# Splitting the experts' weights by casting and accumulating DMAs in a gated attention and mixture-of-experts kernel

**Profile.** The page is one execution under the profiler, slowest core; times in us unless marked ns, Lnnn a source line. Parts: engine busy times, 40 slices in busy tenths (PEclk is TensorE's granted clock), DMA queues, the critical chain, the costliest instruction groups (busy, mean ns, idle before and its releaser), DMA issues.

```text
span 762.6 us, 13699 instructions
## 1 busy us (share of the span) xinstructions
PE 566.6 (74%) x4082; PEld 402.3 (53%) x4136; DVE 509.1 (67%) x1194; ACT 291.2 (38%) x625; POOL 308.4 (40%) x263
## 2 busy tenths in 40 slices
PE   4767676685998675996755625378999999999981
PEld 3654233342665443573532424267777878777760
DVE  4797788465753899279889685954565656555650
ACT  2665665278443221312332221304443344434430
POOL 2254632113110387737534260522444544554441
PEclk9968555598999795997955855558999999999996
DMA  8500000000000042213321023140322232222314
GB/s 271 188 19 39 1 0 0 1 0 1 1 0 1 0 138 83 77 62 110 114 79 55 2 73 96 55 139 19 52 48 43 43 47 50 42 46 45 49 24 130
DMA packets 33045, 42.81 MB, mean 56 GB/s; under 512 B 5382, under 2 KB 29162, under 8 KB 32971
## 3 DMA queue, kind: packets, MB, share of 16 engines
q1 hardware_dynamic: 25515, 31.90, 12.7%
q0 software_dynamic: 7488, 10.39, 8.4%
HBM read 32.88 MB, written 11.47 MB: 58 GB/s over the span
## 4 chain that ended last, share of the span: by engine, by line
PE 47%; DVE 23%; issue 8%; DVEq 6%; ACT 6%; POOL 3%; DMA 3%; SPq 1%; POOLq 1%; ACTq 1%
PE ps L2252 14%; PE ps L2260 7%; PE ps L1790 7%; PE ps L2262 5%; DVE acc L1432 3%; PE ps L2037 3%; DVE stats L1194 3%; PE ps L1977 2%; PE ps L1992 2%; DVE acc L1423 2%; ACT EWS L951 2%; DVE acc L1202 1%; POOL res L639 1%; DMA res<-in_x_dram 1%; PE ps L1973 1%
## 5 line engine op out<-in xcount | busy, mean ns | idle before, releaser
L2252 PE MATMUL ps<-xT,EWS 128*128 128x128 bf16 x1872 | 158.9, 223 | 5.7 <-DVE xT L1701 4.4
L2252 PEld LDWEIGHTS ps<-xT,EWS 128*128 x1872 | 132.3, 100 | 43.0 <-issue 8.1
L1173 ACT ACTIVATE hid<-ps,expert_b 128x128 f32<-128x128 f32 x312 | 84.6, 382 | 109.6 <-PE ps L2252 109.5
L800 POOL DMA_INDIRECT sum_rows<-rows_out,dst_now x39 | 68.1, 1746 | 115.1 <-DVE src_now L1711 92.8
L2260 PE MATMUL ps<-EWS,hid 128*128 x263 | 99.9, 383 | 1.9 <-DVE hid L1720 1.6
L2262 PE MATMUL ps<-EWS,hid 128*128 x312 | 85.3, 274 | 4.0 <-issue 1.4
L1701 DVE COPY xT<-ps 128x512 bf16<-128x512 bf16 x39 | 16.5, 423 | 79.3 <-PE ps L2236 79.3
L791 POOL DMA_INDIRECT rows_in<-split_rows,src_now x39 | 41.6, 1066 | 34.3 <-DVE src_now L1711 23.6
L670 POOL TENSOR_SCALAR EWS<-EWS 128x1024 bf16<-128x1024 f32 x16 | 17.8, 1112 | 86.3 <-ACT EWS L965 79.3
L611 POOL TENSOR_SCALAR rstd<-moments 128x4 f32<-128x4 f32 x28 | 6.8, 242 | 110.0 <-DVEq L1198 109.7
L1432 DVE SCALAR_TENSOR_TENSOR acc<-acc,rstd,beta_s 128x256 f32<-128x256 f32 x48 | 49.3, 1086 | 1.1 <-issue 0.3
(11 more groups left out here) (276 smaller groups left out, 1199.2 us busy)
## 6 DMA issues: line engine op xcount, KB each, us to landing
stage_in<-in_L_ffn_W_dram SPq DMA_DIRECT2D x32, 512.0 KB, 3.3
res<-in_x_dram SPq DMA_DIRECT2D x4, 512.0 KB, 8.7
split_rows<-EWS SPq DMA_DIRECT2D x4, 512.0 KB, 4.9
sum_rows<-res SPq DMA_DIRECT2D x4, 512.0 KB, 4.0
EWS<-in_L_ffn_w_dram SPq DMA_DIRECT2D x1, 1024.0 KB, 9.8
stage_in<-in_L_ffn_w_dram SPq DMA_DIRECT2D x1, 1024.0 KB, 11.8
rows_in<-split_rows,src_now POOLq DMA_INDIRECT x39, 2.9
sum_rows<-rows_out,dst_now POOLq DMA_INDIRECT x39, 3.8
```

The costliest lines, as they stand in the source:

```text
L800: pool.indirect_dma_start(out=sum_rows, out_offset=bass.IndirectOffsetOnAxis(ap=dst_now[:, u:u + 1], axis=0), in_=rows_out[:, u, :], in_of ...
L1173: last = act.activation(hid[:, v, m * P:(m + 1) * P], bank(2 + 2 * v + m // 4)[:, (m % 4) * P:(m % 4 + 1) * P], ACT.Gelu_apprx_tanh, bias= ...
L2252: last = pe.matmul(dst, lhsT, rhs, start=(n == 0), stop=(n == len(terms) - 1))
```

**Timings so far.**

- median of 3 runs: 764.32 us (762.46 to 764.39)
- profiled execution: 764.41 us, span 762.6 us
- granted TensorE clock, mean: 0.815
- busy: TensorE / VectorE / GpSimd / ScalarE: 566.6 / 509.1 / 308.4 / 291.2 us
- 265 to 330 us: VectorE / GpSimd busy: 47.86 / 50.15 us
- 395 to 440 us: VectorE / GpSimd busy: 36.79 / 16.67 us
- 440 to 760 us: TensorE busy: 255.68 us
- software DMA queue: 10.39 MB, 8.4% of 16 engines
- hardware DMA queue: 31.90 MB, 12.7% of 16 engines

**Reference program.**

```python
x = x + tanh(g_xattn[0]) * cross_attention(layernorm(x), ctx)       # 77 context rows
x = x + tanh(g_ffn[0])  * bit_ffn(layernorm(x))                     # 256 -> 1024 -> 256, ternary weights
x = x + tanh(g_xattn[1]) * decoder_block(layernorm(x), ctx)         # causal attention, attention to ctx, ffn
x = x + tanh(g_ffn[1])  * moe(x)                                    # 8 experts, the best 2 of a row

def bit_ffn(x):
    h = gelu(bitlinear(layernorm(x) * g1 + c1, w1, b1))
    return bitlinear(layernorm(h) * g2 + c2, w2, b2)                # rows rounded to 8 bits, weights to -1, 0, 1

def decoder_block(x, ctx):
    norm = layernorm(causal_attention(x) + x)
    norm2 = layernorm(attention(norm's queries, ctx) + norm)
    ff = leaky_relu(norm2 @ W1 + b1, 0.2) @ W2 + b2
    return relu(layernorm(ff + norm2))

for e in range(8):                                                  # moe
    output += (gelu(x @ W1[e] + b1[e]) @ W2[e] + b2[e]) * combine_w[..., e]
```

**Modification.** The high halves are written by DMAs issued from GpSimd that read the float32 weights in HBM and cast them. ScalarE then copies each high half, negated, into the place of the low half, and a second DMA reads the same weights again and adds them there. The loads into the two buffers and the subtractions go. The bias `b2` of the quantised feed-forward and the bias `f2b` of the decoder block's are added by accumulating DMAs between SBUF places instead of GpSimd additions. The row loop's second product moves behind the next row's transposes, and `finish`, which takes the second product's result onto the stream, to the end of a row's work on VectorE. The bank ring of the last batch's turn follows on the first attention's, with its semaphores.

```diff
-            def split_block(n, e, k):
-                hi, lo = block_parts(e, k)
-                pool.wait_ge(block_high, EBLK * (n - EARLY) + k + 1)
-                pool.tensor_tensor(lo, block_in_buffer(k), hi, ALU.subtract).then_inc(block_split, 1)
-            def split_alone(first, end):
...
-                    pool.tensor_copy(hi, block_in_buffer(k))
-                    pool.drain()
-                    pool.tensor_tensor(lo, block_in_buffer(k), hi, ALU.subtract).then_inc(block_split, 1)
+            def load_high(n):
+                for k in range(EBLK):
+                    pool.dma_start(out=block_parts(ORDER[n], k)[0], in_=block_source(ORDER[n], k)).then_inc(high_in[high_set(n)], 16)
+            def load_low(first, end):
                 for at in range(first, end):
+                    n, k = at // EBLK, at % EBLK
+                    pool.wait_ge(block_negated, at + 1)
+                    pool.dma_start(out=block_parts(ORDER[n], k)[1], in_=block_source(ORDER[n], k),
+                                   accum_op=ALU.add).then_inc(low_in, 16)
...
             def a_add_b2(g):
                 pool.wait_ge(a_centred, g + 1)
-                pool.tensor_tensor(r, r, rows4(b2_s), ALU.add).then_inc(a_b2, 1)
+                pool.dma_start(out=res[:, G * g:G * (g + 1), :], in_=rows4(b2_s), accum_op=ALU.add
+                               ).then_inc(a_b2, 16)
...
             def add_bias(b, g):
                 pool.wait_ge(d_nT, GB * b + g + 1)
-                pool.tensor_tensor(a, a, rows4(f2b_s[:]), ALU.add).then_inc(d_bias, 1)
+                pool.dma_start(out=acc[:, b, g, :, :], in_=rows4(f2b_s[:]), accum_op=ALU.add).then_inc(d_bias[g], 16)
...
-                        pool.wait_ge(f_fin, NT)
-                        split_alone(0, 5)
                     if last_turn:
-                        split_late(0, 2)
+                        pool.wait_ge(c_acc, TB * B)
+                        for n in range(EARLY, E - 1):
+                            load_high(n)
                         d_rsqrt(y, 0, 1)
-                        split_late(2, 3)
                         add_bias(y, 0)
                         d_rsqrt(y, 1, 1)
-                        split_late(3, 4)
                         add_bias(y, 1)
+                        load_low(EARLY * EBLK, EARLY * EBLK + 2)
                     else:
+                        pool.wait_ge(f_fin, NT)
+                        for n in range(3):
+                            load_high(n)
                         for g in range(GB):
                             d_rsqrt(y, g, 1)
-                        split_alone(5, 8)
+                        for n in range(3, EARLY):
+                            load_high(n)
                         for g in range(GB):
                             add_bias(y, g)
-                        split_alone(8, 13)
+                        load_low(0, 8)
...
-            for k in range(EBLK):
-                split_block(E - 1, ORDER[E - 1], k)
+            load_high(E - 1)
+            load_low((E - 1) * EBLK, E * EBLK)
...
+            def negate(first, end):
+                for at in range(first, end):
+                    n, k = at // EBLK, at % EBLK
+                    high, low = block_parts(ORDER[n], k)
+                    act.wait_ge(high_in[high_set(n)], 16 * EBLK * len(HIGH_SETS[high_set(n)]))
+                    act.activation(low, high, ACT.Copy, scale=-1.0).then_inc(block_negated, 1)
...
+            NEGATED = (0, 4, 8, 12, 15, 18, EARLY * EBLK)
...
                         d_high(y, 1)
+                    if i >= 2:
+                        negate(NEGATED[i - 2], NEGATED[i - 1])
...
             def finish(t):
                 dve.wait_ge(f_y, t + 1)
+                if t == 0:
+                    dve.wait_ge(a_b2, 16 * NG)
...
                 dve.scalar_tensor_tensor(v, v, rstd2[:, t:t + 1], ln2_b_s, ALU.mult, ALU.add)
-                if 2 <= t < TB:
-                    finish(t - 2)
...
                     centre(t + 1)
+                if 2 <= t < TB:
+                    finish(t - 2)
...
             def second_layer(t):
+                if 2 <= t < TB:
+                    pe.wait_ge(f_fin, t - 1)
...
                 transposes(t)
-                second_layer(t)
+                if t:
+                    second_layer(t - 1)
+            second_layer(TB - 1)
...
-            pe.wait_ge(block_split, E * EBLK)
+            pe.wait_ge(low_in, 16 * EBLK * E)
```

More of the change, by code:

```diff
@@ L126, in block_parts, with block_source @@
             return tuple(expert_w2(e)[:, m:m + HC // 2, part, :] for part in range(2))
-        def block_in_buffer(k):
-            at = stage_in[:, k % 2, :]
-            return at if k < EBLK // 2 else at.rearrange("p (m d) -> p m d", m=HC // 2)
+        def block_source(e, k):
+            if k < EBLK // 2:
+                return E1[e, k * P:(k + 1) * P, :]
+            f0 = (k - EBLK // 2) * (HC // 2) * P
+            return E2[e, f0:f0 + HC // 2 * P, :].rearrange("(m p) d -> p m d", p=P)
         spare = EWS[:, EARLY:E, :].rearrange("p e n -> p (e n)").bitcast(F32)
@@ L329, in gated_blocks_kernel, with high_set @@
         in_vec, in_vec2, in_late = sem("in_vec"), sem("in_vec2"), sem("in_late")
-        block_in = [sem("block_in0"), sem("block_in1")]
-        block_high, block_split = sem("block_high"), sem("block_split")
+        HIGH_SETS = ((0, 1), (2, 3), (4,), (5, 6), (7,))
+        high_in = [sem(f"high_in{s}") for s in range(len(HIGH_SETS))]
+        low_in, block_negated = sem("low_in"), sem("block_negated")
+        def high_set(n):
+            return next(s for s, held in enumerate(HIGH_SETS) if n in held)
         const_made, gates_made = sem("const_made"), sem("gates_made")
@@ L354, in gated_blocks_kernel @@
         d_rstd = [sem(f"d_rstd{g}") for g in range(GB)]
-        d_shift, d_exp, d_pT, d_norm2, d_nT, d_bias = (sem(n) for n in (
-            "d_shift", "d_exp", "d_pT", "d_norm2", "d_nT", "d_bias"))
+        d_bias = [sem(f"d_bias{g}") for g in range(GB)]
+        d_shift, d_exp, d_pT, d_norm2, d_nT = (sem(n) for n in (
+            "d_shift", "d_exp", "d_pT", "d_norm2", "d_nT"))
         d_pre, d_hT, d_norm3, d_relu, d_n4, d_hi, d_lo, d_n4T, d_stored = (sem(n) for n in (
@@ L386, in gated_blocks_kernel, with __init__ @@
         class Ring:
-            def __init__(self, name, first, size, steps, groups):
+            def __init__(self, name, first, size, steps, groups, follows=None):
                 self.first, self.size, self.steps, self.groups = first, size, steps, groups
-                self.full = [sem(f"{name}_full{k}") for k in range(size)]
-                self.read = [sem(f"{name}_read{k}") for k in range(size)]
+                self.base = len(follows.order) if follows else 0
+                self.full = follows.full if follows else [sem(f"{name}_full{k}") for k in range(size)]
+                self.read = follows.read if follows else [sem(f"{name}_read{k}") for k in range(size)]
             def use(self, turn, g, what, half=0):
-                use = turn * self.groups * sum(size for _, size in self.steps)
+                use = self.base + turn * self.groups * sum(size for _, size in self.steps)
                 for name, size in self.steps:
@@ L441, in gated_blocks_kernel @@
         D_STEPS = (("pT", 1), ("att", 2), ("nT", 2), ("pre", 2), ("ff", 2), ("n4T", 2), ("logits", 1))
-        beside_ring, last_ring = Ring("beside", 5, 3, D_STEPS, GB), Ring("last", 0, 6, D_STEPS, GB)
+        beside_ring, last_ring = Ring("beside", 5, 3, D_STEPS, GB), Ring("last", 0, 6, D_STEPS, GB, a_ring)
         def d_ring(b):
@@ L522, in _ @@
                 vec(dst[:], src, in_late)
[L524 to L533, removed]
             sp.wait_ge(b1_high, 2)
@@ L541, in _ @@
             sp.wait_ge(in_b1_rows, 16 * 9)
[L542 to L549, removed]
             def store_split(b, g):
@@ L555, in store_split @@
                     "(j p) n -> p j n", p=P), split3[:, g, :, :].bitcast(F32)).then_inc(d_stored, 16)
[L557 to L561, removed]
             for b in range(B):
@@ L564, in _ @@
                     store_split(b, g)
[L565 to L570, removed]
             sp.wait_ge(d_stored, 16 * GB * B)
@@ L575, in _ @@
                          ).then_inc(gates_stored, 16)
-            for k in range(2, EBLK):
-                load_next(E - 1, k)
             for n in range(NT // 4):
@@ L613, in rsqrt @@
                 pool.tensor_tensor(dst, dst, half, ALU.pow).then_inc(done, 1)
-            def split_block(n, e, k):
-                hi, lo = block_parts(e, k)
-                pool.wait_ge(block_high, EBLK * (n - EARLY) + k + 1)
-                pool.tensor_tensor(lo, block_in_buffer(k), hi, ALU.subtract).then_inc(block_split, 1)
-            def split_alone(first, end):
-                for at in range(first, end):
-                    e, k = at // EBLK, at % EBLK
-                    hi, lo = block_parts(e, k)
```

(68 more changed lines are left out.)

**After the run.** The edit saved 1.5% of the run time.

The changed kernel took 753.0 us (751.85 to 755.99, four runs) against 763.71 us before (762.46 to 764.39): a ratio of 0.9847, 95% interval 0.9815 to 0.9878. It is faster by some 11 us, a third of the 33 us that were forecast. The profiled execution has a span of 752.2 us.

The account below looks back on a forecast made before the run. From 380 to 465 us VectorE sets the order and GpSimd holds it up. Gains of 7 (last turn), 15 (turn before), 3 (routing), 7 (row loop) and 1 (biases) make 33 us: 731 us, range 714 to 757.

Parts of the forecast that it names:

- The step that failed: On GpSimd, 32 subtractions (72 us) and 20 casts give way to issues of casting and accumulating DMAs.
- the ways to the other side: Ways the change could make the kernel slower, chance 0.09; the strongest was the DMA queue, at about 790 us.
- Batch 1's attention beside batch 0's feed-forward: Turn before the last: 15 of 20 subtractions lie beside stretches VectorE leads, up to 26 us; counted as 15 us gained.
- The last turn: Last batch's feed-forward: eight subtractions removed give back some 12 us, less perhaps 5 us for the bias, net 7.
- a bias delayed in the queue: In the last turn, the bias added by DMA must pass the queue and takes back perhaps 5 us.
- The routing: The last expert's four subtractions, beside the routing, give 3 us when removed.
- The row loop: Second product a row later: rounds of 6.88 us become VectorE's own about 5.5 us, gaining 7 us over some six.
- The first bias: Biases on the stream hide little: 1 us gained, as ScalarE's square ends only a microsecond before GpSimd comes free.
- The queue: If accumulating loads take 6 us, experts' products start some 40 us late, time about 790 us; no chance of its own.

**Why the prediction was right in its direction and wrong in its size.**

The main cause of the measured outcome is a pair. Taking GpSimd's two-operand work away frees VectorE: with three useless subtractions put back beside it, four VectorE operations went from 1.67 to 6.42 us and the kernel from 725.5 to 730.1 us. And the drain between the two instructions of GpSimd's reciprocal root now waits for the DMAs that GpSimd itself issues: with a semaphore in its place the changed kernel fell from 753.0 to 725.5 us, while the same swap in the kernel before moved nothing (ratio 0.9981). Without these waits the change is worth some 38 to 42 us, by the kernel before in the one set of runs or the other, and the drains take 28 to 30 of them back. The last turn's new bank ring, the removed casts and the added negations were not run by themselves, so their shares are not shown.

The step that failed is the one that put "issues of casting and accumulating DMAs" in the subtractions' place and priced them as issues alone. Twelve issues do take only 7.9 us against some 17 us for the five blocks that stood there. But the root behind them has a drain between its two instructions, and that drain lasted until the loads had landed: 12.0 us after the twelve loads, 6.2 us after the four of the first bias, 52 us in eight places. The forecast looked at DMAs as work beside the engines and did not ask which instruction of the issuing engine would wait for them. That the measured time lies inside the range of 714 to 757 us is luck: the drains' waits, which cost the time, were not among the ways to the other side that it names. That the kernel without these waits, at 725.5 us, comes near the forecast of 731 is partly luck too, as its terms missed in both directions.

The marks below are starts of VectorE's operations (the first and eighth row's scaling, batch 0's second normalisation, batch 1's first, the routing's first maximum) and of the first expert product, in us from the span's start:

| mark | before | changed | changed, semaphore for the drain |
|---|---|---|---|
| first row scaled | 82.89 | 89.23 | 82.96 |
| eighth row scaled | 124.27 | 126.98 | 120.70 |
| batch 0's feed-forward | 263.66 | 265.52 | 261.96 |
| batch 1's feed-forward alone | 386.72 | 378.99 | 359.43 |
| routing | 465.53 | 463.88 | 433.72 |
| first expert product | 509.87 | 500.61 | 470.39 |
| end of the span | 762.6 | 752.2 | 723.5 |

Each column is one trace. From the eighth row's scaling to batch 0's feed-forward, a stretch in which all these kernels do almost the same work, the seven traces of the kernels and experiments took 138.5 to 144.6 us at granted clocks of 0.85 to 0.81, so a few microseconds of a difference in a stretch that TensorE shares in can be its clock.

Point by point, as differences of neighbouring marks:

- Batch 1's attention beside batch 0's feed-forward was to gain 15 us of a possible 26, the rest being hidden behind TensorE. The stretch took 123.1 us before, 113.5 in the changed kernel and 97.5 with the semaphore. So 25.6 us were there, and the drains left 9.6 of them. The discount was a wrong guess in one direction and the drain an oversight in the other. But the 25.6 us are not VectorE's release alone: VectorE was busy for 98.8, 62.9 and 62.8 us of the stretch, and TensorE, whose granted clock was 0.83, 0.87 and 0.97, for 92.8, 93.0 and 84.0 us. How much of the gain the clock gave was not tested.
- The last turn was to gain 7 us, a bias delayed in the queue included. It took 78.8 us before, 84.9 in the changed kernel, 74.3 with the semaphore: a loss of 6 us where the drains stand, 4.5 us of gain without them. A further wait stays there even with the semaphore: the second group's root waits in GpSimd's order behind the bias, which waits for ScalarE, which waits for loads before it negates; VectorE stood 4.7 us for it.
- The routing was to gain 3 us and gained 7.6 (44.3 to 36.7 us). This term was too small: the four subtractions there ran into VectorE's operations on the path one after another, and each cost 1.8 to 1.9 us. Two operations of 32 columns, with one tensor operand each, took 1.93 and 2.00 us before and 0.18 and 0.23 after; the lines stand below.
- The row loop was to gain 7 us over six rounds of 6.88 us. The mechanism held, the round fell to 5.44 us and was VectorE's own. The count was wrong, and six rounds of 6.88 - 5.5 us are 8 us and not 7: on VectorE the seven rounds had taken 4.8 to 6.9 us before, only one of them the full 6.9, so the loop fell from 41.4 to 37.7 us. With the new order alone in the kernel before, the same 3.6 us showed, and the time was 761.9 us against 766.4.
- The first bias was to give 1 us. Its DMAs cost instead: the first row was scaled at 89.23 us, not 82.89, because the root's drain waited 6.2 us for them. With the semaphore it was scaled at 82.96. With this bias added by GpSimd again the changed kernel took 750.6 us, which is not clear of the noise of 753.0.
- The queue, the strongest way to the other side, did not decide. (The 790 us named for it do not follow from its own figures: with the experts' products 40 us late and nothing else changed it would be 804 us.) The accumulating loads took 8.6 us to land in the median, more than the 6 us feared for one, but they overlap. The first expert product was released by VectorE's copy of its rows, not by the weights, and came 9 us earlier than before. The queue's load shows only through the drains.

The page "SBUF — State Buffer" of the Trainium skill, section "SBUF: two separate sides", says that VectorE and GpSimd share one port pair under an exclusive lock, which an operation of VectorE needs in a mode that uses both its ports, and with two operands in SBUF when GpSimd's reads SBUF. The traces agree on the second case: beside the three subtractions the operations with both operands in SBUF took 6.42 instead of 1.67 us, and in the kernel before the four that read one operand from PSUM kept their 1.66 us beside a subtraction:

```profile
272.94 1.66 DVE L1449 SCALAR_TENSOR_TENSOR acc<-ps,total,acc 128x256 f32<-128x256 f32 x4
273.26 2.13 POOL L629 TENSOR_TENSOR EWS<-stage_in,EWS 128x1024 bf16<-128x1024 f32 x1
```

Two operands are not the whole condition, though. In the routing two operations with one tensor operand in SBUF were held up too; no run here shows in which mode they ran. The kernel before, then the changed one:

```profile
480.11 4.20 POOL L619 TENSOR_TENSOR EWS<-stage_in,EWS 128x1024 bf16<-128x1024 f32 x2 [12.75 <-ACT EWS L825]
480.34 1.93 DVE L1664 TENSOR_SCALAR place_hi<-place 128x32 f32<-128x32 f32 x1
482.35 2.00 DVE L1666 TENSOR_SCALAR place_hi<-place_hi 128x32 f32<-128x32 f32 x1
```

```profile
478.53 0.18 DVE L1640 TENSOR_SCALAR place_hi<-place 128x32 f32<-128x32 f32 x1
478.78 0.23 DVE L1642 TENSOR_SCALAR place_hi<-place_hi 128x32 f32<-128x32 f32 x1
```
